# Two attentions of a decoder layer turned to keys on partitions, ternary rounding moved off VectorE

### What does this kernel compute?

```python
x = layernorm(x + attn(x))          # 16 query heads of 64, 4 key heads, rotary, no mask
x = layernorm(x + xattn(x, ctx))    # 16 heads of 16, mask over keys, biases
x = layernorm(x + ffn(x))           # 256 -> 1024 -> 256

def attn(x):
    q, k, v = heads(x @ Wq), heads(x @ Wkv)       # 4 query heads share one key head
    q, k = q * cos + rotate_half(q) * sin, k * cos + rotate_half(k) * sin
    return softmax(q @ k.T / 8) @ v @ Wo + bo
def xattn(x, c):
    q, k, v = x @ Wq.T + bq, c @ Wk.T + bk, c @ Wv.T + bv
    return softmax(q @ k.T / 4 + mask * -1e9) @ v @ Wo.T + bo
def bit_linear(x, w):    # x rounded to 8 bits by its row's maximum, w to -1, 0, 1 by its mean |w|
    return act_quant(x) @ weight_quant(w).T
def ffn(x):
    return bit_linear(silu(depthwise_conv3(bit_linear(x, w1))), w2)
```

### Which lines change?

- Self attention: rotary is done on transposed projections (head dimension on partitions, tables and mask turned once on TensorE), all 4 batches in five groups. The q/k split and its transposes and copies go. Scores are fp32 matmuls over 32 rows (one key head to each quarter of the array, two halves of the head), keys on partitions, 4 heads in one 512-column bank.
- The maximum per query is taken over all heads of a query block: VectorE reduces 32x32 blocks with its transpose, TensorE turns the 128x128 of partial maxima, VectorE reduces again and spreads the negative maximum to the own blocks, and a matmul of ones adds it into the score banks.
- One exponential per bank of 4 heads, straight into the weights of the product with the values; a column of ones in the values gives the sums. The result is divided on VectorE after that product, turned on TensorE and copied by ScalarE.
- Cross attention likewise: keys for all batches at once with biases on ScalarE, fp32 scores over 32 rows, mask added in PSUM, no transposed probabilities, no transposed inverse sums.
- Ternary weights: scaling and the last subtraction on ScalarE, clamping on GpSimd, instead of three passes on VectorE.
- Loads, PSUM banks and the order of steps on all engines are new; in the feed-forward 4 instead of 1 of the 8 scaling steps run on VectorE.

```diff
-            for i in range(HG):
-                for r in range(2):
-                    g, half = 2 * a + r, slice(DH * r, DH * r + DH)
-                    q = slice((8 * a + 2 * i + r) * S, (8 * a + 2 * i + r + 1) * S)
-                    out_ = bank[A_S[b][g]][:, i * S:(i + 1) * S]
-                    mm(out_, qT[:, b % 2, q], kT[:, b % 2, g * S:(g + 1) * S], start=True, stop=False)
-                    last = mm(out_, qT[half, b % 2, q], kT[half, b % 2, (G + a) * S:(G + a + 1) * S], start=False, stop=True)
...
+            def a_scores(b, *free):
...
+                for half in range(2):
+                    for g in range(G):
+                        at = slice(32 * g, 32 * g + 32)
+                        last = mm(bank[A_S[b][g]][:, :], kT[at, half, t], qT[at, half, :, t], start=(half == 0), stop=(half == 1))
...
+            def a_col_max(b, g):
...
+                dve.tensor_reduce(tmax[:, b % 2, g, 0:16], bank[A_S[b][g]][:, :].rearrange("p (n s) -> p n s", s=32), AX.X, ALU.max,
+                                  apply_transpose=True).then_inc(a_max, 1)
+            def a_turn_max(b, *free):
...
+                turn_max(bank[A_MAXT[b]], tmax[:, b % 2, :, :]).then_inc(a_mturned, 1)
+            def turn_max(to, m):
+                return pe.transpose(to[:, 0:P], m.rearrange("p g n -> p (g n)"), ident[:, :])
+            def a_negative(b):
...
+                dve.tensor_reduce(nmax[:, b % 2, :], bank[A_MAXT[b]][:, 0:P].rearrange("p (k s) -> p s k", k=4), AX.X, ALU.max,
+                                  negate=True).then_inc(a_nmax, 1)
+            def a_own_blocks(b):
...
+                dve.tensor_tensor(shift[:, b % 2, :, :], nmax[:, b % 2, :].rearrange("p (e s) -> p e s", e=1).broadcast_to([P, 16, 32]),
+                                  block_mask[:, :, :], ALU.mult).then_inc(a_blocks, 1)
+            def a_shift(b):
...
+                for g in range(G):
+                    at = slice(32 * g, 32 * g + 32)
+                    last = mm(bank[A_S[b][g]][:, :], ones[at, :], shift[at, b % 2, :, :].rearrange("p n s -> p (n s)"),
+                              start=False, stop=True, skip_group_check=True)
...
             def a_exps(b, g):
-                for i in range(4):
-                    last = act.activation(prob[:, b % 2, g, i, :], bank[A_S[b][g]][:, i * S:(i + 1) * S], ACT.Exp,
-                                          bias=nmax[:, b, g, i:i + 1], accum_out=rsum[:, b, g, i:i + 1])
+                act.activation(probT[:, b % 2, g, :, :].rearrange("p i s -> p (i s)"), bank[A_S[b][g]][:, :], ACT.Exp).then_inc(a_exp, 1)
...
+            def a_weigh(b, u, *free):
...
+                for h in range(lo, hi):
+                    g, i = 2 * (h // 8) + h % 2, h % 8 // 2
+                    last = mm(bank[A_W[b][u]][:, (h - lo) * (DH + 1):(h - lo + 1) * (DH + 1)], probT[:, b % 2, g, i, :],
+                              v_sb[:, b, g, :], start=True, stop=True)
...
+            def a_divide(b, u):
...
+                dve.tensor_tensor(o[:, b % 2, lo * DH:hi * DH].rearrange("p (n d) -> p n d", d=DH),
+                                  bank[A_W[b][u]][:, 0:(hi - lo) * (DH + 1)].rearrange("p (n d) -> p n d", d=DH + 1)[:, :, 0:DH],
+                                  rinv[:, b % 2, lo:hi].rearrange("p (n d) -> p n d", d=1).broadcast_to([P, hi - lo, DH]),
+                                  ALU.mult).then_inc(a_o, 1)
...
+            def ternary_round(j):
+                act.activation(stage_w[j], stage_w[j], ACT.Identity, scale=wscale[:, j:j + 1], bias=magic[:, 0:1]).then_inc(w_rounded, 1)
...
+            def ternary_clamp(j):
+                pool.tensor_scalar(stage_w[j], stage_w[j], MAGIC + 1.0, MAGIC - 1.0, ALU.min, ALU.max).then_inc(w_clamped, 1)
```

More of the change, by code:

```diff
@@ L17 @@
 HG = H // G
-NQKV = (H + 2 * G) * DH
-NSPLIT = (H + G) * 2 * DH + G * DH
+HF = DH // 2
+T = B * S
+NPIECE = HG + 2
+PV = NPIECE - 1
 WS = 256.0
@@ L27 @@
 FFN = ((0, 1), (2,), (3,))
-CHUNKS = tuple(4 // len(g) for g in FFN)
+CHUNKS = tuple(4 // len(c) for c in FFN)
 PARTS = tuple(FC // n for n in CHUNKS)
 FIRST_PART = tuple(sum(PARTS[:c]) for c in range(len(FFN)))
[L31 to L59, removed]
@@ L67 @@
-ROUND_VECTOR, ROUND_POOL = ((0, 1), ())
+UNITS = (0, 6, 12, 16)
+HI_PLACE = (1, 2, 3, 4, 5, 6)
+ROT_VECTOR, ROT_POOL = ((2, 0), (2, 1)), ((0, 0), (0, 1), (1, 0), (1, 1), (3, 0), (3, 1), (4, 0), (4, 1))
+SCALE_VECTOR, SCALE_POOL = ((0, 2), (0, 3), (1, 1), (2, 1)), ((0, 0), (0, 1), (1, 0), (2, 0))
+A_PROJ = ((0, 1), (3, 4), (5, 6), (7, 2), (3, 4))
+A_V = (1, 6)
+TABLES_T = 2
+MASK_T = 0
+A_S = ((0, 5, 6, 1), (2, 7, 0, 3), (5, 4, 6, 1), (0, 7, 5, 4))
+A_MAXT = (7, 1, 3, 6)
+A_W = ((4, 5, 6), (7, 0, 3), (2, 2, 7), (5, 7, 5))
@@ L71, in count @@
+A_OT = ((4, 1, 2), (7, 0, 7), (7, 5, 4), (4, 3, 1))
+A_WO = (2, 3, 0, 7)
+A_X1T = (2, 0, 1, 3)
+B_K = (3, 4)
+B_V = (4, 2)
+B_Q = (1, 4, 2, 6)
+B_S = ((6, 1, 2, 3), (5, 6, 4, 0), (2, 7, 1, 5), (4, 3, 0, 6))
+B_MAXT = (4, 2, 0, 7)
+B_W = (3, 4, 2, 4)
+B_OT = (1, 3, 7, 2)
+B_WO = (3, 6, 5, 1)
+C_X = (1, 3, 4)
+C_UP = ((2, 1, 5, 7), (0, 6), (3, 2))
+C_MAX = (5, 5, 0)
+C_SPREAD = (7, 7, 6)
+C_DOWN = (1, 4, 3)
+W_TOTAL = 2
 def count(per_batch, b, j):
     return per_batch * b + j + 1
-def xhead(j, i):
-    return 8 * (i // 2) + 4 * (j // 2) + 2 * (i % 2) + j % 2
@@ L110, in decoder_layer @@
         conv_sb = sb("conv_sb", [FC, 4])
-        tab = sb("tab", [4, DH])
-        bo_t, xbq_t, xbk_t, xbv_t, xbo_t = (sb(n, [D]) for n in ("bo_t", "xbq_t", "xbk_t", "xbv_t", "xbo_t"))
-        ident, ident16 = sb("ident", [P]), sb("ident16", [P], fp16)
-        ones = sb("ones", [P])
[L115 to L128, removed]
+        tab, tabT = sb("tab", [4, DH]), sb("tabT", [4, S])
+        bo_t, xbv_t, xbo_t = (sb(n, [D]) for n in ("bo_t", "xbv_t", "xbo_t"))
+        xbq_c, xbk_c = sb("xbq_c", [KC]), sb("xbk_c", [KC])
+        kscale, kbias = sb("kscale", [2]), sb("kbias", [KC, 2])
+        ident = sb("ident", [P])
+        ones = sb("ones", [P])
+        pick_half, pick_block, block_mask = sb("pick_half", [2]), sb("pick_block", [16]), sb("block_mask", [16, 32])
+        eps_ln, mhalf, magic = sb("eps_ln", [1]), sb("mhalf", [1]), sb("magic", [2])
+        x_in, xt_in = sb("x_in", [B, D]), sb("xt_in", [KC, B, S])
+        xt_h, xt_l = sb("xt_h", [KC, T], fp16), sb("xt_l", [KC, T], fp16)
+        qT, kT = sb("qT", [2, HG, T]), sb("kT", [2, T])
+        turn = sb("turn", [2, 2, T])
+        v_sb = sb("v_sb", [B, G, DH + 1])
+        tmax, nmax, shift = sb("tmax", [2, G, 32]), sb("nmax", [2, 32]), sb("shift", [2, 16, 32])
+        probT = sb("probT", [2, G, HG, S])
+        rinv, o, oT = sb("rinv", [2, H]), sb("o", [2, H * DH]), sb("oT", [2, OC, S])
+        tab_g = o[:, 0, 0:4 * G * HF].rearrange("p (t g d) -> p t g d", t=4, g=G)
         res1, st1, mv1 = sb("res1", [2, D]), sb("st1", [B, 6]), sb("mv1", [B, 2])
@@ new lines, in load_q, with load_tokens @@
+            def load_q(i):
+                for a in range(2):
+                    at = (a * HG + i) * P
+                    sp.dma_start(piece(None, 1 + i)[:, :, a * P:(a + 1) * P], rows(w_qkv, KC)[:, :, at:at + P]).then_inc(l_w[1 + i], 16)
+            def load_tokens(dst, src, done):
+                for c in range(KC):
+                    sp.dma_start(dst[:, c, :, :], src[:, c * P:(c + 1) * P, :].rearrange("b p s -> p b s")).then_inc(done[c], 16)
+            load_kv(0, H * DH)
+            load_tokens(xt_in, x_t, l_xt)
@@ new lines, in _ @@
+            sp.dma_start(tab[:, :, :], tables).then_inc(l_tab, 16)
+            for i in range(HG):
+                load_q(i)
+            load_kv(PV, H * DH + G * DH)
+            load_tokens(ct_in, ctx_t, l_ct)
+            for j, w in enumerate((xwk, xwv)):
+                sp.dma_start(staged(3072 + j * KC * D, KC, D), rows(w, KC)).then_inc(l_xw, 16)
+            sp.dma_start(mask_in[:, :, :], mask.rearrange("b a p n -> p (b a) n")).then_inc(l_m, 16)
+            for dst, src in ((xbk_c, xbk), (xbq_c, xbq)):
+                on_rows(dst, src, l_xbias)
@@ L279, in _ @@
+            for dst, src in ((xbv_t, xbv), (xbo_t, xbo)):
+                on_all(dst, src, l_xbias)
             on_all(bo_t, bo, l_bo)
             sp.dma_start(x_in[:, :, :], x.rearrange("b p n -> p b n")).then_inc(l_x, 16)
[L281 to L284 removed]
@@ L349, in c_multiply, with as_rotary, rotated @@
+        def as_rotary(n, flat):
+            return flat.rearrange("p (i b s) -> p i b s", i=2, b=2) if n else flat.rearrange("p (b s) -> p b s", b=B)
+        def rotated(engine, n, half):
+            engine.wait_ge(a_prod, 2 * n + half + 1)
+            dst = rotary(n, half)
+            engine.tensor_tensor(dst, dst, as_rotary(n, turn[:, n % 2, half, :]),
+                                 ALU.add if half else ALU.subtract).then_inc(ROT_DONE[n, half][0], 1)
         def c_multiply(engine, c, i):
@@ new lines, in b_queries @@
+            def b_queries(b):
+                act.wait_ge(l_xbias, 64)
+                act.wait_ge(b_qproj, b + 1)
```

(226 more changed lines are left out.)

1222 lines of the change are left out of this document (456 added, 766 removed).

### Where does the old version spend its time?

The page is one execution under the profiler, slowest core; times in us unless marked ns, Lnnn a source line. Parts: engine busy times, 40 slices in busy tenths (PEclk is TensorE's granted clock), DMA queues, the critical chain, the costliest instruction groups (busy, mean ns, idle before and its releaser), DMA issues.

```text
span 188.7 us, 3211 instructions; the slowest of 8 cores (183.4 to 188.7 us)
## 1 busy us (share of the span) xinstructions
PE 140.9 (75%) x990; PEld 91.2 (48%) x990; DVE 144.1 (76%) x335; ACT 115.5 (61%) x375; POOL 89.5 (47%) x143
## 2 busy tenths in 40 slices
PE   0096949958899999999999999686693766418360
PEld 0031435435564856757576776474582454305230
DVE  2238397996938859876478296977979999999973
ACT  2240206649776788677899999998899406703000
POOL 2302999979289497522812244064212015700751
PEclk9999979995589999999999999879998556955555
DMA  5978469870000000000000000000000000000011
GB/s 128 251 177 254 124 61 217 290 273 13 0 5 0 0 0 0 3 0 0 2 3 2 0 3 0 2 3 0 0 3 0 2 0 0 3 0 2 0 56 56
DMA packets 8992, 9.13 MB, mean 48 GB/s; under 512 B 528, under 2 KB 7952, under 8 KB 8976
## 3 DMA queue, kind: packets, MB, share of 16 engines
q1 hardware_dynamic: 8976, 8.93, 17.9%
HBM read 8.40 MB, written 0.52 MB: 47 GB/s over the span
## 4 chain that ended last, share of the span: by engine, by line
PE 45%; DVE 22%; SPq 13%; DMA 7%; issue 6%; ACT 4%; POOL 1%; POOLq 0%; DVEq 0%; ACTq 0%
DVE stage L992 7%; DMA stage<-in_w_t 7%; PE bank L1428 7%; PE bank L1401 5%; PE bank L1362 5%; PE bank L1400 5%; SPq L282 5%; PE bank L1409 4%; PE bank L1418 4%; DVE cmax L1017 3%; SPq L289 3%; DVE stage L1009 2%; PE bank L1490 2%; PE bank L1565 2%; SPq L266 2%
## 5 line engine op out<-in xcount | busy, mean ns | idle before, releaser
L634 ACT ACTIVATE prob<-prob,nmax 128x128 f32<-128x128 f32 x64 | 24.9, 404 | 0.7 <-DVE nmax L926 0.7
L601 ACT ACTIVATE prob<-bank,nmax 128x128 f32<-128x128 f32 x64 | 22.8, 388 | 2.2 <-DVE nmax L870 2.2
L345 POOL TENSOR_SCALAR prob<-prob,rinv 128x128 f32<-128x128 f32 x36 | 16.5, 476 | 10.0 <-DVE rinv L875 10.0
L1354 PE MATMUL bank<-wqkv_h,xt_h 128*128 128x512 f16 x24 | 11.1, 461 | 12.0 <-POOL xt_l L380 11.3
L870 DVE TENSOR_REDUCE nmax<-bank 128x4 f32<-128x512 f32 x16 | 10.5, 682 | 11.8 <-PE bank L1401 11.8
L1400 PE MATMUL bank<-kT,qT 128*128 128x128 f16 x64 | 15.1, 236 | 1.0 <-ACT kT L564 0.8
L1428 PE MATMUL bank<-wo_w,oT 128*128 128x256 f32 x64 | 15.5, 384 | 0.0
L992 DVE SCALAR_TENSOR_TENSOR stage<-bank,conv_sb,stage 128x127 f32<-128x127 f32 (+1 forms) x48 | 15.2, 381 | 0.2
L354 POOL TENSOR_TENSOR stage<-stage,bc 128x512 f32<-128x512 f32 x7 | 9.6, 1404 | 11.9 <-ACT bc L564 11.9
L1401 PE MATMUL bank<-kT,qT 64*128 64x128 f16 x64 | 15.0, 234 | 0.0
L920 DVE SCALAR_TENSOR_TENSOR prob<-bank,mask_in 128x512 f32<-128x512 f32 x16 | 10.4, 679 | 6.0 <-PE bank L1480 6.0
(11 more groups left out here) (144 smaller groups left out, 397.7 us busy)
## 6 DMA issues: line engine op xcount, KB each, us to landing
stage<-in_w_t SPq DMA_DIRECT2D x2, 1024.0 KB, 13.9
stage<-in_w_qkv SPq DMA_DIRECT2D x3, 512.0 KB, 7.7
wo_w<-in_w_o SPq DMA_DIRECT2D x1, 1024.0 KB, 16.4
x_in<-in_x SPq DMA_DIRECT2D x1, 512.0 KB, 14.2
ct_in<-in_ctx_t SPq DMA_DIRECT2D x1, 512.0 KB, 7.6
xt_in<-in_x_t SPq DMA_DIRECT2D x1, 384.0 KB, 13.7
stage<-in_xwk SPq DMA_DIRECT2D x1, 256.0 KB, 11.1
stage<-in_xwv SPq DMA_DIRECT2D x1, 256.0 KB, 11.8
```

The costliest lines, as they stand in the source:

```text
L345: last = engine.tensor_scalar(prob[:, b % 2, g, i, :], prob[:, b % 2, g, i, :], rinv[:, b, g, i:i + 1], 1.0, ALU.mult, ALU.mult)
L601: last = act.activation(prob[:, b % 2, g, i, :], bank[A_S[b][g]][:, i * S:(i + 1) * S], ACT.Exp, bias=nmax[:, b, g, i:i + 1], accum_out=rs ...
L634: last = act.activation(prob2[:, j, i, :], prob2[:, j, i, :], ACT.Exp, bias=nmax2[:, b, j, i:i + 1], accum_out=rsum2[:, b, head:head + 1])
L1354: mm(out_, lh, rh, start=(k == 0), stop=False)
```

### How long did it take before?

| what | us |
|---|---|
| median of 3 runs (lowest, highest) | 189.03 (188.76, 190.54) |
| the profiled execution: span of its slowest core | 188.7 |
| spans of the 8 cores | 183.4 to 188.7 |
| busy: TensorE (PE), VectorE (DVE) | 140.9, 144.1 |
| busy: ScalarE (ACT), GpSimd (POOL) | 115.5, 89.5 |
| page, share of the chain that ended last | PE 45%, DVE 22%, DMA issue 13%, DMA 7% |
| page, transposes of probabilities on PE, first and second attention | 10.7 and 9.8 |
| page, reads of the accumulated sums on ACT, first and second attention | 14.6 and 13.0 |
| page, output projection of the first attention on PE, 64 x 128x256 fp32 | 15.5 |

### Faster or slower?

The kernel now needs 2.1% more time.

The changed kernel takes 193.28 us (median of 4; 192.91 to 194.88) against 189.18 us before: ratio 1.021, interval 1.014 to 1.027. It is 2% slower, 31 us above the forecast of 162. The profiled execution's slowest core took 193.1 us.

A forecast was written before the change was run, and what follows sets the result against it. It took TensorE, with ScalarE close behind, to bound the middle and VectorE alone the end: first scores near 30 us, about 82 to the feed-forward, about 50 for the end, 162 us; 150 to 177 in 8 of 10 cases.

The forecast's parts named there:

- about 30 stood: Start of the kernel: the first scores still start near 30 us, after loads and projections.
- 82 stood: Stretch from first scores to the feed-forward: 109 us before, to shrink by a quarter to about 82.
- some 15 us more than before for weighing and turning the outputs: Attentions on TensorE: weighing and turning the outputs would cost some 15 us more than before.
- TensorE saves about 20 to 25 us net: Middle of the kernel: dropped scores and probability transposes outweigh the new matmuls, saving TensorE about 20 to 25 us.
- Scores and shifts: Attentions on TensorE: all new scores and shifts estimated at 18 us, with 32-row matmuls four abreast.
- longer chain of every batch: Attentions: each batch's maximum, turn, shift and exponential in sequence keeps the middle from falling below about 82 us.
- "About 40 us" off and "about 18" on: VectorE: loses splits, probability divisions and ternary passes (about 40 us), pays about 18 for shifts, divisions and scaling.
- The end takes about 50: Feed-forward, set by VectorE alone and unchanged but for three more scaling steps: about 50 us.
- the strongest way named to the other side: TensorE: 32-row fp32 matmuls run one after another, adding some 50 us, about 210 us; slower by over 1%: 0.09.
- The exponentials: Attentions on ScalarE: 128 exponentials become 32 of 512 columns at about 0.61 us, 20 us together.
- the transposing reduction: Maxima on VectorE: the transposing reduction was assumed to cost the 0.68 us of the plain one.
- the 55 us forecast for exponentials and sum reads alone: ScalarE: exponentials and sum reads, 75 us together, become 20 us of exponentials.

The follow-up runs named there:

- cheap weighing: Exponentials and values of both attentions kept in fp16, against the changed kernel with nothing else altered: 179.12 us, ratio 0.944.

### Why was the prediction wrong?

It forecast 162 us and a gain of 14%; the kernel took 193.28 us, 2% longer than before. **The main cause is the weighing, the product of the probabilities with the values, with the fp32 probabilities as weights**: every batch loads them 32 times in each attention, for 17 or 65 columns of values. It costs TensorE 35.3 us (15.1 and 20.2) where the product with the values as weights cost 14.1 (8.4 and 5.7). With probabilities and values in fp16, all else as changed, the kernel took 179.1 us: 14.2 of the 31 us of error, and the difference between 2% slower and 5.6% faster.

By the parts of the sum, on the slowest core: the first scores started at 33.5 us where about 30 stood, the stretch from there to the first convolution tap took 100.7 us where 82 stood, and the end 58.9 where 50 stood. So 19 of the 31 us of error lie in the middle, where TensorE was to save its time.

- **The step that failed: "some 15 us more than before for weighing and turning the outputs", and so "TensorE saves about 20 to 25 us net".** The weighing alone cost 21 us more, and turning the outputs 8.1 (5.4 and 2.7), which the kernel before did not need: 29 us where 15 stood. Scores and shifts cost 24.3 us (7.9, 5.3, 4.6 and 6.5) where 18 stood. TensorE's busy time, which was to fall, rose from 140.9 to 142.5 us. In the weighing it is the loads that cost: at full clock 32 loads with 17 columns take 3.64 us, and with 65 columns also 3.64 us. With fp16, which needs 16 loads, the same product of one batch took 0.55 us. The Trainium skill, "TensorE: Matmul & The Clock Gate", section "Weight-path perf modes — Fast Weight Load (FWL) and DoubleRow", says that the fast weight load is not used for fp32; the 3.64 against 0.55 us agree in direction.
- **The granted clock was missing from the sum.** It was 1.00 from 100 to 110 us before, and no term allowed for its fall. In the cross attention it fell from 1.00 to 0.50, on the slowest core during back-to-back weighing; the last weighing took 7.01 us there in place of 1.93, with VectorE waiting 4.69 us for it. Streaming 65 columns to each load and filling 24 more matmuls into TensorE's waits raised the clock of the stretch from 115 to 125 us from 0.64 to 0.86 and that from 135 to 145 us from 0.72 to 1.00; the kernel fell from 193.3 to 188.2 us. That run has more work, not less, so some 5 us hung on the clock. The Trainium skill, "TensorE: Matmul & The Clock Gate", section "What's actually happening", says "the default state is throttled, and activity releases the throttle"; the run with more work and less time agrees, while the fall during matmuls without a gap does not follow from that sentence, and its cause stays open.
- **The warning in the sum, the "longer chain of every batch", was not the first limit**, as far as one profiled run shows. Without the cross attention's maximum, turn and shift the four cores that can be compared gained 1 us; on one of them TensorE's clock stayed at 0.50 from 112 to 128 us and the four weighings grew from 19.7 to 22.0 us. That this took back the gain is argued, not shown. With cheap weighing the same edit gained 6.7 us (179.1 to 172.4): then VectorE or that chain is the limit.
- **VectorE's part was too hopeful.** "About 40 us" off and "about 18" on would be 22 us; its busy time fell by 13.7 (144.1 to 130.4). With cheap weighing VectorE was 98 to 100% busy from 125 to 145 us.
- **"The end takes about 50"** was 59 us from the first convolution tap (134.2 us) to the end on the slowest core, and 49 before. VectorE was busy for 46.9 us of it, 2.9 more than before, and idle for 7 us more; 4.69 of these are the wait for the last weighing. With cheap weighing the end took 54 us. Giving the feed-forward its old order and split gained nothing (195.5 us, and 178.7 with cheap weighing), so the order is no cause.
- **Right:** matmuls over 32 rows run about four abreast (sixteen of 512 fp32 columns in 2.00 us, where one after another they would take some 7.8 at the rate of the output projection), so the strongest way named to the other side, their running one after another, did not happen. The Trainium skill, "TensorEngine Tiling (Array Packing)", section "Theoretical Speedup", gives up to 4x for dimensions up to 32; this trace agrees. The exponentials, at 17.1 us where about 20 stood, and the transposing reduction, at 690 ns (682 before without the transpose), came as forecast. ScalarE as a whole fell by 47.7 us, less than the 55 us forecast for exponentials and sum reads alone. That time bought little: ScalarE was half idle from 100 to 110 us, while TensorE was busy for 8.95 of the 10 us.

Open: how the 14.2 us divide between the loads and the clock they bring; whether the smaller number of loads or the quicker single load does more in fp16; what the values as weights would cost in the changed kernel, which no run tried; and what exactly holds the last 10 us between 172.4 and 162.

### What carries over to other kernels?

When a change swaps which operand of a small product is the weight, count weight loads and their type before columns: here 32 fp32 loads a batch cost 3.64 us at full clock with 17 columns as with 65, and 16 loads in fp16 took 0.55. Where work is taken off TensorE, read the granted clock of the stretch afterwards, and price what remains at the half clock too. A chain that looks like the limit can be worth little to shorten while a dearer step stands behind it: leaving out the cross attention's maximum gained 1 us with the dear weighing (on the four cores compared) and 6.7 us with the cheap one. Take the dear step away first.

### What was not expected of the hardware?

- On the slowest core the clock fell to one half in the midst of matmuls that followed each other without a gap (98 to 100 us, TensorE busy 2.00 of 2.00 us), while a 65-column weighing of the self attention ran at 1.00 throughout (32 instructions in 3.79 us from 46.2 us on). On the other seven cores the first 17-column weighing held the full clock too (3.64 us).
- Work added to TensorE made the kernel faster (188.2 against 193.3 us), and taking the cross attention's maximum away hardly did (186.9 to 188.5 us on the four cores compared, against 187.8 to 189.5).
- The gains of cheap weighing in the two attentions do not add: 7.9 and 2.5 us alone, 14.2 together.
